# First mixture of a four-layer graph and expert kernel: sixteen row and result buffers, four of weights, plans with tiles on partitions, paddings issued one per tile, late gate weights formed by VectorE

## The chip, the cores and the metric

The kernel runs on one core of a Trainium2 chip, as one program with one launch. The metric is the device time of that launch in microseconds (us). The core has TensorE (PE in the profile, its weight loads PEld), VectorE (DVE), ScalarE (ACT), GpSimd (POOL) and the queue of SyncE (SP). Each engine works through its own instructions in order and waits on semaphores.

## What is computed

Four blocks, each added to its input `x` of 64 graphs with 128 nodes and 128 features. The change touches the second one, a mixture of experts with two experts for each node:

```python
x = x + _L0_gnn_ref(_layernorm(x), adj, ...)      # graph attention, 8 heads
x = x + _L0_ffn_ref(_layernorm(x), ...)           # first mixture: 16 experts, hidden 256
x = x + _L1_gnn_ref(_layernorm(x), adj, ...)      # three recurrent graph layers
x = x + _L1_ffn_ref(_layernorm(x), ...)           # second mixture: 8 experts, hidden 512

# _L0_ffn_ref
probs = softmax(x @ gate_w + gate_b); top_probs, top_idx = top_k(probs, 2)
top_probs = top_probs / sum(top_probs)
hidden = silu(x @ w1[e]) * (x @ w2[e]);  expert_out = hidden @ w3[e]
out = sum over the two chosen e of top_probs * expert_out
```

## The kernel before

**Groups.** The 64 graphs are worked as 16 groups of four (`G13`, `G14`, `G15` are the last three). In the attention each step of `attention_steps` works on five groups at once, at five stages; the last stage (S) is the gate of the first mixture: logits, the two largest (`choose_first`, `choose_second`), the rank of each node within its expert (`ranks`), the slot of each node's row in DRAM (`pick_slots`), the gate weights (`weights`, four GpSimd operations after ScalarE's exponential `gap_exp`), the node's number (`number`) and eight scatters of rows to DRAM (`send`, L681: one indirect DMA for each graph and choice).

**Tiles.** A mixture then reads those rows back in tiles of 128 rows that belong to one expert; the first mixture has 144 tiles, the second 136. Which expert and which row a tile has is worked out on the chip (`plan_tiles`: tiles of each expert; `plan_table`, L1617 to L1628: from these, on one partition, the expert `tile_expert` and first row `tile_row` of every tile). The first mixture has two plans. The first needs only the first 12 groups and gives 80 tiles (`TA`); VectorE forms it in the last attention step. The second gives the other 64 and is formed in the middle of the first tiles. At the end of each expert's rows there is a block of padding rows (`nobody`), which SyncE writes (`pads`, L489): 16 of them in the first mixture, one after the other, ahead of the load of tile 44.

**The pipeline of tiles.** `tile_steps` runs step s on every engine; a step works on several tiles at different stages, written `t.back(n)` for the tile n steps ago. In step s of the first mixture:
- SyncE (L516) loads tile s into one of eight buffers of `x_tile`, after the result of tile s-8 has landed in DRAM (`x_tile` also holds the destination numbers that the result's scatter reads).
- TensorE transposes tile s-1 (L987), multiplies tile s-2 by the expert's `w1` and `w2` (L997, eight records) and tile s-4 by `w3` (L1008, four records).
- ScalarE copies the transposed tile s-1 (L1265) and applies silu to tile s-2 (L1271).
- VectorE copies the expert's weights for tile s-1 to a place that matmuls can read with a fixed address (L1688, `w_nows`, two buffers: it waits until the matmuls of tile s-3 are done), multiplies silu with the other half for tile s-2 (L1700, `hidT`), and copies the result of tile s-4 from PSUM (L1711, `y_tile`, four buffers: it waits until the scatter of tile s-8 has landed).
- GpSimd scatters the result of tile s-5 to DRAM (L723, one indirect DMA).

The first 32 to 48 steps are written out, each with a piece of other work (`lead`) in front: the end of the attention and the gates of the last groups, on every engine. All the other steps are loops with eight tiles in a turn. After the last result has landed, the recurrent block fetches the results (`wide<-pairs`), and its first instruction on VectorE is L1731.

Of the kernel before, what the change touches and what calls it, by code (L numbers as in the profile page):

```python
# [70 lines left out]
class Tile:  # L71


    def __init__(self, i, off):
        self.i, self.off, self.g, self.m = i, off, i * 8 + off, off % 8

    def back(self, n, T):

        if isinstance(self.g, int) and not 0 <= self.g - n < T:
            return None  # L80
        return Tile(self.i, self.off - n)

    def uses(self, n):

        return self.i * (8 // n) + self.off // n + 1
# [25 lines left out]
def two_layers(nc, x, adj, gat_w, gat_a1, gat_a2, gat_emb, gat_gamma, gat_beta, gate0_w, gate0_b, w1, w2, w3,  # L111
               gru_w, w_ih, w_hh, b_ih, b_hh, gate1_w, gate1_b, v1, c1, v2, c2, out):
    with ExitStack() as ctx:
# [71 lines left out]
        def by_graph(t):  # L185
# [37 lines left out]
        hidT = wide[:, 4:8, :]  # L223
        w_nows = [pair(18), pair(12)]
        y_tile = one(8).rearrange("p (k d) -> p k d", k=4)
# [6 lines left out]
        skip = sb("skip", [P, E0])  # L232
        expert_f = sb("expert_f", [1, T0])
# [55 lines left out]
        m_count, m_pad, m_padded, m_trash, m_table, m_chain = (  # L289
            sem(n) for n in ("m_count", "m_pad", "m_padded", "m_trash", "m_table", "m_chain"))  # L290
# [45 lines left out]
        def tile_steps(eng, T, work, ahead=8, lead=None, cut=None, join=None):  # L336
# [4 lines left out]

            for s in range(ahead):
                if lead:
                    lead(s)
                work(Tile(0, s), T)
            if cut:
                with eng.Fori(ahead // 8, cut // 8) as i:
                    for c in range(8):
                        work(Tile(i, c), T)
                if join:  # L350
                    join()
            with eng.Fori((cut or ahead) // 8, T // 8) as i:
                for c in range(8):
                    work(Tile(i, c), T)
            for s in range(T, T + 6):
                work(Tile(0, s), T)
# [55 lines left out]
        count_banks = [small[:, Q * E0:(Q + 1) * E0], tp3[:, 2 * Q * E0:(2 * Q + 1) * E0], small[:, 0:E1]]  # L412

# [17 lines left out]
        def _(sp):  # L431
# [46 lines left out]
            def mixture(k):  # L478
# [3 lines left out]
                def pads():  # L482

                    sp.wait_ge(m_pad, k + 1)
                    if k == 0:
                        sp.wait_ge(s_nobody, 1)
                    for e in range(E):
                        row = sp.value_load(pad_i[0:1, e:e + 1], min_val=0, max_val=E * CAP - P)
                        sp.dma_start(rows[k][bass.ds(row, P), :], nobody[:, e, :]).then_inc(m_padded, 16)  # L489

                def lead(s):
                    if s == 44:
# [1372 lines left out]
```

## Time and profile before

| | us |
|---|---|
| three runs | 1640.63, 1642.13 (median), 1644.06 |
| the profiled execution: its own time | 1642.87 |
| its span, first to last instruction | 1641.0 |
| busy: TensorE, VectorE, ScalarE, GpSimd | 1319.3, 1004.5, 790.4, 745.6 |
| mean granted TensorE clock, as a share of full speed | 0.928 |
| first tile's transpose in the first mixture, last tile's | 469.27, 767.24 |

Times below are us from the span's start. The profile is one execution, so a stage's length in it is good to about as much as the three runs differ. The span lies 1.9 us below the execution's own time, and the execution's own time 0.7 above the median. A busy TensorE is not TensorE at its peak, since matmuls overlap and their ends are modelled; the distance between the starts of two tiles tells more.

### The profile page before, as it was taken

To read this page: it belongs to the slowest core of one execution; us is meant where nothing else is said; L and a number is where in the kernel's file an instruction comes from. 1 tells how busy PE (TensorE), PEld (TensorE's weight loads), DVE (VectorE), ACT (ScalarE), POOL (GpSimd) and SP (SyncE) were. 2 spreads that over 40 slices of the span, in tenths; PEclk is the share of its full clock that TensorE was granted. 3 is DMA by queue.
4 is the path that set the end of the run, shared out by engine and by line. 5 is a ranking of instruction groups with operands and counts; after the bars stand their busy time and mean duration, and the time that the engine had idled before them with its cause. 6 is when DMAs were issued, how large, how long until landed. Compare 5 with 4: busy or idle time off the path is not lost.

```text
span 1641.0 us, 38746 instructions
## 1 busy us (share of the span) xinstructions
PE 1319.3 (80%) x9444; PEld 1040.5 (63%) x9475; DVE 1004.5 (61%) x3325; ACT 790.4 (48%) x1869; POOL 745.6 (45%) x926
## 2 busy tenths in 40 slices
PE   4999999999867759997589888888891399999930
PEld 1777777777766658897245555555551399999930
DVE  3477878787865636665367777777764344444445
ACT  3566666666543223333355555555551255555510
POOL 3126565656566635555000534463445454545420
PEclk9999999999989879999699999999995699999975
DMA  5401111110012222223300101110000122222246
GB/s 151 141 29 35 47 34 45 33 45 21 21 42 66 68 67 80 77 80 112 108 26 27 40 28 43 47 39 26 17 24 28 58 67 67 67 65 68 65 128 204
DMA packets 117578, 99.96 MB, mean 61 GB/s; under 512 B 16737, under 2 KB 106369, under 8 KB 117505
## 3 DMA queue, kind: packets, MB, share of 16 engines
q1 hardware_dynamic: 86288, 49.20, 11.0%
q0 software_dynamic: 17568, 37.31, 6.9%
q10 hardware_dynamic: 13648, 12.58, 2.5%
q8 instruction: 32, 0.52, 0.1%
q14 instruction: 42, 0.34, 0.1%
HBM read 55.95 MB, written 43.09 MB: 60 GB/s over the span
## 4 chain that ended last, share of the span: by engine, by line
PE 40%; DVE 17%; issue 12%; POOL 12%; DMA 9%; ACT 6%; SPq 2%; DVEq 1%; another core or an unknown queue 0%; ACTq 0%; POOLq 0%
PE ring L997 9%; PE heads L1008 9%; POOL rows L681 6%; DMA pairs<-wide,x_tile 3%; PE small L997 3%; DMA wide<-pairs 3%; DVE stats L1396 2%; DMA x_tile<-rows 2%; PE ring L1062 2%; PE tp L987 2%; POOL rstd L649 2%; PE ring L1064 2%; PE ring L1063 2%; PE heads L856 2%; DVE xs L1731 1%
## 5 line engine op out<-in xcount | busy, mean ns | idle before, releaser
L723 POOL DMA_INDIRECT pairs<-wide,x_tile x280 | 275.8, 985 | 274.5 <-DVE wide L1713 137.9
L681 POOL DMA_INDIRECT rows<-yg,slot_u x256 | 258.1, 1008 | 103.2 <-issue 63.9
L997 PE MATMUL ring<-wide 128*128 128x128 f32 x1680 | 238.8, 286 | 8.7 <-DVE wide L1688 5.3
L1008 PE MATMUL heads<-w_sb,wide 128*128 x1664 | 234.6, 278 | 0.4 <-DVE wide L1711 0.4
L997 PEld LDWEIGHTS ring<-wide 128*128 128x128 f32 x1680 | 209.7, 196 | 20.1 <-issue 9.1
L1008 PEld LDWEIGHTS heads<-w_sb,wide 128*128 128x128 f32 x1664 | 211.6, 195 | 0.8 <-issue 0.7
L1688 DVE COPY wide<-w_sb 128x512 f32 x280 | 121.4, 434 | 144.5 <-PE ring L997 59.3
L1283 ACT ACTIVATE wide<-ring,c_cols 128x128 f32<-128x128 f32 x408 | 116.1, 369 | 86.4 <-PE ring L997 84.4
L856 PE MATMUL heads<-values_all,wide 128*128 128x128 f32 x1024 | 143.4, 284 | 0.1
L987 PE MATMUL tp<-ident,x_tile 128*128 128x128 f32 x280 | 82.6, 295 | 59.0 <-DMA x_tile<-rows 54.8
L856 PEld LDWEIGHTS heads<-values_all,wide 128*128 128x128 f32 x1024 | 126.1, 194 | 0.3 <-issue 0.3
L819 PE MATMUL ring<-sel,s_parts 80*128 80x128 bf16 x1024 | 123.4, 220 | 0.0
L1163 ACT ACTIVATE ring<-ring 128x512 f32<-128x512 f32 x128 | 74.2, 580 | 89.3 <-PE ring L819 87.8
L819 PEld LDWEIGHTS ring<-sel,s_parts 80*128 80x128 bf16 x1024 | 90.3, 98 | 22.9 <-issue 5.2
L751 POOL TENSOR_TENSOR rstd<-var_eps,minus_half 128x4 f32<-128x4 f32 x16 | 16.5, 1034 | 188.2 <-DVE var_eps L1748 188.2
L1731 DVE SCALAR_TENSOR_TENSOR xs<-wide,gate_all,xs 128x128 f32 (+1 forms) x256 | 73.3, 347 | 45.8 <-DMA wide<-pairs 41.0
L649 POOL TENSOR_TENSOR rstd<-var_eps,minus_half 128x4 f32<-128x4 f32 x48 | 52.7, 1098 | 87.6 <-DVE var_eps L1463 87.2
L997 PE MATMUL small<-wide 128*128 128x128 f32 x560 | 81.1, 290 | 11.3 <-issue 10.8
L1760 DVE SCALAR_TENSOR_TENSOR wide<-small,gru_b,wide 128x512 f32<-128x512 f32 x48 | 35.9, 749 | 85.7 <-ACT wide L1301 85.7
L987 PEld LDWEIGHTS tp<-ident,x_tile 128*128 128x128 f32 x280 | 40.8, 146 | 70.2 <-issue 57.6
L1536 DVE TENSOR_REDUCE rowmax<-ring 128x4 f32<-128x512 f32 x64 | 44.3, 693 | 66.7 <-remote 49.1
L1124 ACT ACTIVATE yg<-xs,shift,rstd 128x256 f32 (+1 forms) x128 | 66.3, 589 | 39.0 <-POOL shift L744 32.3
(234 smaller groups left out, 2802.8 us busy)
## 6 DMA issues: line engine op xcount, KB each, us to landing
x_tile<-rows SPq DMA_DIRECT2D x280, 66.0 KB, 1.8
wide<-pairs SPq DMA_DIRECT2D x16, 512.0 KB, 3.9
wide<-pairs ACTq DMA_DIRECT2D x16, 512.0 KB, 4.4
pairs<-wide,x_tile POOLq DMA_INDIRECT x280
xs<-in_x_dram SPq DMA_DIRECT2D x16, 256.0 KB, 3.0
adj_in<-in_adj_dram SPq DMA_DIRECT2D x16, 256.0 KB, 3.4
w_sb<-in_L_ffn_w_dram SPq DMA_DIRECT2D x2, 2048.0 KB, 13.9
rows<-yg,slot_u POOLq DMA_INDIRECT x256, 2.3
```

The source lines that it names most:

```text
L649: pool.tensor_tensor(rstd3[:, :], var_eps3[:, :], minus_half[:, :], ALU.pow).then_inc(gates[k]["rstd"], 1)
L681: pool.indirect_dma_start(rows[layer], bass.IndirectOffsetOnAxis(ap=slot_u[:, G.b, q, k:k + 1], axis=0), yg[:, G.b, q, k, :], None).then_i ...
L723: pool.indirect_dma_start(results[k], bass.IndirectOffsetOnAxis(ap=x_tile[:, a.m, D:D + 1].bitcast(U32), axis=0), y_tile[:, a.m % 4, :], N ...
L819: return pe.matmul(bank[:, cols], s_parts[0:KP, G.b, cols], sel[0:KP, H + h, :], start=False, stop=stop, skip_group_check=again)
L856: ins = pe.matmul(heads[:, q // 2, c:c + P], probs[:, h % 2, q * P:(q + 1) * P], values_all[:, G.b, v:v + P], start=True, stop=True, skip_ ...
L987: pe.transpose(xT_bank(a, k), x_tile[:, a.m, 0:D], ident[:, :]).then_inc(t_["xTp"], 1)
L997: ins = pe.matmul(bank[:, c * P:(c + 1) * P], w_nows[k][:, a.m % 2, c * P:(c + 1) * P], xT_tile[:, a.m % 4, :], start=True, stop=True)
L1008: ins = pe.matmul(bank, hidT[:, a.m % 4, c * P:(c + 1) * P], w_out[:, bass.ds(e, 1), c, :], start=(c == 0), stop=(c == C - 1))
L1163: act.activation(bank, bank, ACT.Relu, scale=1.0 / SLOPE - 1.0).then_inc(p_relu, 1)
L1283: ins = act.activation(hidT[:, a.m % 4, cols], h_banks[a.m % 4][:, cols], ACT.Gelu, bias=c1_cols[:, bass.ds(e * (H1 // P) + c, 1)])
L1688: dve.tensor_copy(w_nows[k][:, a.m % 2, :], w_in[:, bass.ds(e, 1), :].rearrange("p a h -> p (a h)")).then_inc(t_["w"], 1)
L1731: ins = dve.scalar_tensor_tensor(x_of(q), got[:, G.b, q, k, :], weight(G, q, k), x_of(q), ALU.mult, ALU.add)
```

## The change

All of it is in the first mixture, apart from the function for the second's plan, which keeps its form.

- **Buffers.** `x_tile` and `y_tile` get 16 buffers each, `w_nows` gets four. SyncE's load of tile s now waits for the scatter of tile s-16, and VectorE's copy of a result for the scatter 16 tiles earlier. VectorE copies the weights of tile s in step s, one step earlier than before. A loop turn has 16 tiles. Since the landing semaphores are still eight for loads and four for scatters, two waits are new: SyncE waits for the load of tile s-8 before it issues tile s, and GpSimd waits for the landing of scatter a-4 before it issues scatter a.
- **Paddings.** The 16 padding writes are issued one ahead of each of the loads 40 to 55.
- **Plans.** The table is formed with a tile on each partition: `plan_columns` (nine short VectorE operations, ten in the second plan), two TensorE transposes that turn the two columns into rows (`table_rows`), and two VectorE copies from PSUM (`plan_rows`).
- **Gate weights** of `G13` to `G15`, which GpSimd formed in its lead, are formed by VectorE (steps 2, 7 and 21). GpSimd's `number` and the sends of `G13` and `G14` move by a step or three.
- **Moved.** TensorE's transposes of the recurrent weights (`gru_weights`) go from steps 27 and 30 to 8 and 10, ScalarE's copies of them from 28 and 31 to 9 and 11.

```diff
-        x_tile = sb("x_tile", [P, 8, DR])
+        x_tile = sb("x_tile", [P, 16, DR])
...
-        w_nows = [pair(18), pair(12)]
-        y_tile = one(8).rearrange("p (k d) -> p k d", k=4)
+        w_nows = [wide[:, 16:20, :], pair(12)]
+        y_tiles = [wide[:, 6:10, :].rearrange("p a (k d) -> p (a k) d", d=D),
+                   one(8).rearrange("p (k d) -> p k d", k=4)]
+        Y_BUFS, W_BUFS = (16, 4), (4, 2)
...
# SyncE
+                    if 40 <= s < 40 + E0:
+                        pad(s - 40)
...
-                        if not early(a, 8):
-                            sp.wait_ge(t_["out"][a.m % 4], 16 * (a.uses(4) - 2))
+                        if not early(a, a.W):
+                            sp.wait_ge(t_["out"][a.m % 4], 16 * (a.uses(4) - a.W // 4))
+                        if a.W > 8 and not early(a, 8):
+                            sp.wait_ge(t_in[a.m % 8], 16 * (a.uses(8) - 1))
...
-                    tile_steps(sp, T, work, 48, lead, TA, all_sent)
+                    tile_steps(sp, T, work, 16, 64, lead, TA, all_sent)
...
# GpSimd
-                if s in (0, 10, 24):
-                    G = {0: G13, 10: G14, 24: G15}[s]
-                    weights(G, 0)
+                if s in (0, 8, 24):
+                    G = {0: G13, 8: G14, 24: G15}[s]
                     number(G, 0)
...
-                for G, at in ((G13, (0, 1, 3, 5)), (G14, (11, 14, 17, 20)), (G15, (25, 28, 31, 34))):
+                for G, at in ((G13, (0, 2, 3, 4)), (G14, (9, 12, 15, 18)), (G15, (25, 28, 31, 34))):
...
                         pool.wait_ge(t_["y"], a.g + 1)
+                        if a.W > 8 and not early(a, 4):
+                            pool.wait_ge(t_["out"][a.m % 4], 16 * (a.uses(4) - 1))
...
# TensorE
+                    if h == 3 and A and isinstance(A.g, int) and A.g == NG - 1:
+                        table_rows(0, TA)
...
+            def table_rows(part, T):
+                pe.wait_ge(m_cols, part + 1)
+                for j in range(2):
+                    ins = pe.transpose(row_banks[part][:, j * T:(j + 1) * T], table_t[0:T, j:j + 1], ident[0:T, 0:T])
+                ins.then_inc(m_rows, 1)
...
# VectorE
                     if h == 1 and A and isinstance(A.g, int) and A.g == NG - 1:
-                        planner(0)
+                        plan_tiles(0, 0, TA)
+                        plan_columns(0)
+                    if h == 3 and A and isinstance(A.g, int) and A.g == NG - 1:
+                        plan_rows(0, 0, TA)
...
+            def plan_rows(part, lo, T):
+
+                dve.wait_ge(m_rows, part + 1)
+                dve.tensor_copy(tile_expert[:, lo:lo + T], row_banks[part][:, 0:T])
+                dve.tensor_copy(tile_row[:, lo:lo + T], row_banks[part][:, T:2 * T]).then_inc(m_table, 1)
...
+            def weights(G):
+
+                ch = Chain(dve, w_chain, 3, G.g)
+                dve.wait_ge(g_egap, G.g + 1)
+                at = graphs(gate_all, G.g)
+                ch.step(dve.tensor_scalar(wsum[:, :], egap[:, :], 1.0, None, ALU.add))
+                ch.step(dve.reciprocal(wgt[:, :, 0], wsum[:, :]))
+                dve.tensor_copy(at[:, :, 0], wgt[:, :, 0])
+                ch.step(dve.tensor_tensor(at[:, :, 1], wgt[:, :, 0], egap[:, :], ALU.mult))
...
-                if s == 24:
+                if s == 21:
+                    weights(G15)
+                if s == 23:
                     plan_tiles(0, 1, T0 - TA)
-                if s == 28:
-                    plan_table(0, 1, T0 - TA, TA, (10, 16))
+                if s == 26:
+                    plan_columns(1)
+                if s == 29:
+                    plan_rows(1, TA, T0 - TA)
...
-                    a = t.back(1, T)
+                    a = t.back(k, T)
                     if a:
                         e = dve.value_load(tile_expert[0:1, bass.ds(a.g, 1)], min_val=0, max_val=E - 1)
-                        if not early(a, 2):
-                            dve.wait_ge(t_["hp"], a.g - 1)
+                        if not early(a, W_BUFS[k]):
+                            dve.wait_ge(t_["hp"], a.g + 1 - W_BUFS[k])
```

## Rows read from the trace of the kernel before

**Rows 1.** Windows: length, busy of PE, PEld, DVE, ACT, POOL, clock, DMA, GB/s
```profile
469.30:558.50 89.20, 61.02 (x421) 56.41 (x421) 53.96 (x179) 31.41 (x83) 55.85 (x64) 0.84 0.19 56
558.50:580.60 22.10, 19.85 (x158) 18.11 (x156) 12.88 (x37) 8.02 (x25) 13.62 (x14) 1.00 0.27 80
...
597.80:767.20 169.40, 162.53 (x1287) 151.60 (x1288) 103.00 (x294) 64.04 (x198) 93.18 (x98) 0.98 0.27 77
```

**Rows 2.** Timeline of SyncE's queue, 540 to 605: start, length, what
```profile
577.97 17.15 SPq L489 DMA_DIRECT2D rows<-nobody  x16
```

**Rows 3.** Timeline of TensorE, 540 to 605 (in brackets: idle before, releaser)
```profile
597.80 0.47 PE L987 MATMUL tp<-ident,x_tile 128*128 128x128 f32 x1 [17.17 <-DMA x_tile<-rows]
```

**Rows 4.** Chain of waits, longest pieces: start, length, what
```profile
676.41 2.40 DMA pairs<-wide,x_tile
679.63 1.82 DMA x_tile<-rows
```

**Rows 5.** Timeline of VectorE, three stretches: the operations of a tile step
```profile
488.92 0.43 DVE L1688 COPY wide<-w_sb 128x512 f32 x1
...
489.60 0.28 DVE L1711 COPY wide<-heads 128x128 f32<-128x128 f32 x1
...
661.70 0.43 DVE L1688 COPY wide<-w_sb 128x512 f32 x1 [0.45 <-PE small L997]
...
662.51 0.28 DVE L1711 COPY wide<-heads 128x128 f32<-128x128 f32 x1
663.13 0.43 DVE L1688 COPY wide<-w_sb 128x512 f32 x1 [0.34 <-issue]
```

**Rows 6.** Timeline of TensorE, 653 to 664 and 692 to 696
```profile
662.23 1.13 PE L997 MATMUL ring<-wide 128*128 128x128 f32 x8
...
692.23 0.27 PE L987 MATMUL tp<-ident,x_tile 128*128 128x128 f32 x1
...
693.68 0.27 PE L987 MATMUL tp<-ident,x_tile 128*128 128x128 f32 x1
```

**Rows 7.** Groups, TensorE, 1320 to 1540: count | busy, mean ns | idle
```profile
L987 PE MATMUL tp<-ident,x_tile 128*128 128x128 f32 x109 | 30.5, 280 | 0.2 <-DMA x_tile<-rows 0.2
```

**Rows 8.** Waits, 466 to 560: who, for whom, us in total, times, longest
```profile
PE small L997 <- issue: 10.6, 4, 3.3
PE tp L987 <- DMA x_tile<-rows: 6.2, 3, 3.4
PE ring L997 <- DVE wide L1688: 5.3, 3, 2.4
```

**Rows 9.** Timeline of VectorE: first and last operation of each table, one before
```profile
445.47 0.17 DVE L1600 TENSOR_TENSOR taken<-taken,tiles_f 128x16 f32<-128x16 f32 x1
445.68 1.48 DVE L1617 TENSOR_TENSOR wide<-tile_no,ends 1x1280 f32<-1x1280 f32 x1
...
454.70 0.23 DVE L1628 TENSOR_TENSOR tile_row<-expert_f,start_f 1x80 int32<-1x80 f32 x1
...
541.89 1.20 DVE L1617 TENSOR_TENSOR wide<-tile_no,ends 1x1024 f32<-1x1024 f32 x1
...
548.16 0.21 DVE L1628 TENSOR_TENSOR tile_row<-expert_f,start_f 1x64 int32<-1x64 f32 x1
```

**Rows 10.** Timeline of TensorE, 438 to 466: the last step's attend of head 2
```profile
452.25 1.11 PE L856 MATMUL heads<-values_all,wide 128*128 128x128 f32 x8
```

**Rows 11.** Timeline of GpSimd: a `weights`, its `number`, a scatter
```profile
463.93 0.21 POOL L658 TENSOR_TENSOR wsum<-egap,ones_q 128x4 f32<-128x4 f32 x1
...
466.05 0.20 POOL L674 COPY yg<-pair_no 128x8 uint32<-128x8 uint32 x1 [0.19 <-POOL gate_all L667]
...
505.41 0.96 POOL L723 DMA_INDIRECT pairs<-wide,x_tile  x1 [0.31 <-issue]
```

**Rows 12.** Groups, 596 to 770, GpSimd: count | busy, mean ns | idle
```profile
L723 POOL DMA_INDIRECT pairs<-wide,x_tile x99 | 95.0, 960 | 91.7 <-DVE wide L1711 50.4 <-issue 41.3
```

**Rows 13.** Chain of waits, 766 to 792: the last scatter
```profile
776.46 6.11 DMA pairs<-wide,x_tile
```

More of the change, by code:

```diff
@@ L334, in attention_steps, with tile_steps @@
                 step(Group(g // 2, g % 2))
-        def tile_steps(eng, T, work, ahead=8, lead=None, cut=None, join=None):
+        def tile_steps(eng, T, work, W=8, ahead=None, lead=None, cut=None, join=None):
+            ahead = ahead or W
             for s in range(ahead):
@@ L344, in tile_steps @@
                     lead(s)
-                work(Tile(0, s), T)
+                work(Tile(0, s, W), T)
             if cut:
-                with eng.Fori(ahead // 8, cut // 8) as i:
-                    for c in range(8):
-                        work(Tile(i, c), T)
+                with eng.Fori(ahead // W, cut // W) as i:
+                    for c in range(W):
+                        work(Tile(i, c, W), T)
                 if join:
                     join()
-            with eng.Fori((cut or ahead) // 8, T // 8) as i:
-                for c in range(8):
-                    work(Tile(i, c), T)
+            with eng.Fori((cut or ahead) // W, T // W) as i:
+                for c in range(W):
+                    work(Tile(i, c, W), T)
             for s in range(T, T + 6):
-                work(Tile(0, s), T)
+                work(Tile(0, s, W), T)
         def recurrence_steps(eng, work):
@@ L480, in mixture, with pad, lead @@
                 t_ = tiles[k]
-                def pads():
-                    sp.wait_ge(m_pad, k + 1)
-                    if k == 0:
-                        sp.wait_ge(s_nobody, 1)
[L487 to L492, printed above, removed]
-                        pads()
+                def pad(e):
+                    row = sp.value_load(pad_i[0:1, e:e + 1], min_val=0, max_val=E * CAP - P)
+                    sp.dma_start(rows[k][bass.ds(row, P), :], nobody[:, e, :]).then_inc(m_padded, 16)
+                def lead(s):
+                    if s == 40:
+                        sp.wait_ge(m_pad, 1)
+                        sp.wait_ge(s_nobody, 1)
+                    if 40 <= s < 40 + E0:
+                        pad(s - 40)
                 def all_sent():
@@ L506, in mixture @@
                 else:
-                    pads()
+                    sp.wait_ge(m_pad, 2)
+                    for e in range(E):
+                        pad(e)
                     all_sent()
@@ L724, in work @@
                             results[k], bass.IndirectOffsetOnAxis(ap=x_tile[:, a.m, D:D + 1].bitcast(U32), axis=0),
-                            y_tile[:, a.m % 4, :], None).then_inc(t_["out"][a.m % 4], 16)
+                            y_tiles[k][:, a.m % Y_BUFS[k], :], None).then_inc(t_["out"][a.m % 4], 16)
                 if k == 0:
-                    tile_steps(pool, T0, work, 40, lead)
+                    tile_steps(pool, T0, work, 16, 48, lead)
                 else:
@@ L1012, in mixture @@
                 if k == 0:
-                    tile_steps(pe, T, work, 32, lead, TA, all_planned)
+                    tile_steps(pe, T, work, 16, 32, lead, TA, all_planned)
                 else:
@@ L1287, in mixture @@
                 if k == 0:
-                    tile_steps(act, T, gated, 32, lead)
+                    tile_steps(act, T, gated, 16, 32, lead)
                 else:
@@ L1814, in _ @@
             recurrence_steps(dve, recurrence)
-            planner(1)
+            plan_tiles(1, 0, T1)
+            plan_table(T1)
             plan_chain.end()
```

111 lines of the change are left out of this document (65 added, 46 removed).

## The prediction, made before the changed kernel was run

> **What bounds the kernel now.** I read the page first. TensorE is busy most of the span, but the slices between 440 and 800 us are uneven, and there the change works. So I cut the first mixture with the windows view at TensorE's transposes of tile 32 and tile 143 and at the one long gap [rows 1]. Three stages come out. In the first, 469.3 to 558.5, 32 tiles pass, 89.2/32 = 2.79 us each, with the last groups' gates and the second plan between them. Then tiles pass at 1.6 to 1.7 us until 580.6. From 597.8 to 767.2 it is 99 tiles at 169.4/99 = 1.71 us. Between them TensorE stands still.
>
> The still time has one cause. SyncE's queue spends 577.97 to 595.12 on 16 padding writes, 17.15/16 = 1.07 each [rows 2], and no load is issued meanwhile; TensorE then has waited 17.17 us for a tile's rows [rows 3].
>
> The pace of 1.71 I compare with what TensorE can do. Twice in a row nothing is late, and two transposes stand 693.68 - 692.23 = 1.45 us apart [rows 6]: that is the floor. Two things hold it above that. The chain of waits goes again and again through a scatter and the load that it lets go [rows 4]: a scatter starts at 676.41, is down 2.40 later, SyncE issues the load at 679.63, it lands 1.82 later. That is 5.0 us out of the 8 x 1.71 = 13.7 us in which a buffer of `x_tile` goes round. And the weight copy is just late: one ends at 661.70 + 0.43 = 662.13 [rows 5], the matmuls that read it start at 662.23 [rows 6]. With two buffers, copy, matmuls, silu product and result copy follow each other in a ring of two tiles.
>
> In the first stage the waits view shows TensorE held three ways [rows 8]: 10.6 us under "issue" (four waits, in the timeline each ending with a weight copy, so VectorE was late; the view names no releaser), 5.3 us openly for the weight copy, 6.2 us for rows. VectorE is late because gate work and the plan stand ahead of the copy in its queue. The clock is 0.84 there and 1.00 or 0.98 later [rows 1]; a TensorE that pauses gets a lower clock after it, which makes these waits dearer than their length.
>
> **The change part by part.** *First plan.* The table now takes 454.93 - 445.68 = 9.25 us on VectorE [rows 9]. After the change: nine short operations at 445.68 - 445.47 = 0.21, 1.9 us, so the columns are there at about 447.6. But the rows are asked for by TensorE behind its attend of head 2, whose records end at 453.36 [rows 10]; with two small transposes and two copies VectorE goes on at about 454.3. Nine microseconds become 0.6, because VectorE then waits for TensorE. Bounds: nothing, and 3 us if less work on VectorE also lets the other engines' heads pass sooner. I take 0.5.
>
> *Lead stage.* VectorE is busy 54.0 us in it [rows 1]. A tile step occupies it 0.43 + 0.42 + 0.28 = 1.13 (the 0.42 is L1700, between the two operations of [rows 5]), so 31 steps are 35.0 and the other work is 18.9. Of that the second table goes, 548.37 - 541.89 = 6.5 [rows 9]; ten column operations (2.1) and two copies (0.4) come, and three `weights` with five operations at about 0.2 each, 3 x 0.9 = 2.7. New: 17.6. A step on VectorE takes at least 489.60 - 488.92 = 0.68 from weight to result copy and 663.13 - 662.51 = 0.62 to the next weight copy [rows 5], 1.30 together. So if VectorE never waited the stage would take 31 x 1.30 + 17.6 = 57.9 us. That is the lower end. The upper end: nothing but the shorter work counts, 89.2 - (18.9 - 17.6) - 3 = 85. What lies between is how far TensorE can go on while VectorE does gate work. Before, the copy that TensorE reads in step s+1 was made in VectorE's step s, behind that step's lead; now it is made in step s-1. So TensorE has two steps in hand while VectorE is in a lead, 2.9 us instead of 1.45. The lead pieces are 1 to 4 us long, so most of a piece is now covered, not all of it, and ScalarE's table loads and the gate chain (transposes, logits, choice, rank, each on another engine) stay. The ten or so pieces save up to 1.45 each: 15, and the 6.2 us for rows go too, partly the same time. I take 71 us for the stage, the middle of 58 and 85: a gain of 18.
>
> GpSimd in that stage: a scatter takes 0.96 and the gap before the next is 0.31 [rows 11], 1.27. It loses three `weights` of 466.05 - 463.93 = 2.1, which were in front of sends. From its first scatter at about 483 it has 143 results, 16 sends and 4 us of small things: 159 x 1.27 + 4 = 206, so it could be done at 689. It falls behind by a few tiles in the lead stage, which 16 buffers hold, and catches up later. It doesn't bound my sum, but it bounds any hope beyond it.
>
> *Paddings.* SyncE needs about 1.07 for a padding and about as much for a load, 2.2 for a tile against TensorE's 1.5. Over 16 tiles it loses 11 us. In front of them it is ahead: a load goes out when the scatter 16 tiles earlier is down, which is one buffer round of 13.7 minus issue and landing of the load (0.8 + 1.8, [rows 4]) = 11 us after that tile's transpose, while 16 tiles take 16 x 1.5 = 24 us; with 1.8 to land, 24 - 11 - 2 = 11 us are in hand, and more in the lead stage's slow tiles. 11 against 11 or more: the hole of 17.2 goes. If cover is short by GpSimd's lag, a stall of up to 8 comes back.
>
> *Pace.* With 16 buffers a tile's round of 13.7 us stands against 16 x 1.45 = 23, so no load is late; with the copy made a step earlier, the ring takes three tiles instead of two (3.1 us for 3) and isn't late either. VectorE's 1.30 and GpSimd's 1.27 (with one more wait; SyncE has one more too) lie under 1.45. TensorE's floor is left, plus what loops cost. The second mixture tells that: there no row is late (0.2 us idle for 109 tiles), a tile has 17 matmul records against 13 here, and it takes 220/109 = 2.02 [rows 7] where 17/13 x 1.45 = 1.90. That is 6% over, some of it missing records and some the turn of its loop. I take 1.52 here. Tiles 32 to 143 now take 767.2 - 558.5 = 208.7; after: 111 x 1.52 = 168.7. Gain 40, the hole's 17 in it. Bounds: 1.47 gives 45.5, 1.65 gives 25.5.
>
> *End.* The last scatter starts at 776.46, 9.2 after the last transpose, and needs 6.11 to land [rows 13], beside the next weights' load. With 16 result buffers it needn't wait for earlier landings; its own landing stays. Gain 2, between 0 and 4. The moved `gru_weights` and sends change no sum: about 1 us each, in steps that have cover of 2.9.
>
> *A rule against it.* GpSimd's scatters now meet more VectorE copies. In the loop 99 scatters average 960 ns with a weight copy of every tile beside them [rows 12]; the one of [rows 11], in the lead, has 0.96 too. The Trainium skill (SBUF — State Buffer, section "SBUF: two separate sides", its warning on the "DVE blocks DMA" trap) says that GpSimd can't write descriptors while VectorE runs an fp32 copy from SBUF to SBUF in its two-port mode. By that rule each scatter would be late by up to a copy, and the pace would be GpSimd's at about 1.7, no gain in the loop; by the row it is 1.27. Here trace and rule differ, and I go by the trace.
>
> **Sum.** 0.5 + 18 + 40 + 2 = 60.5. The profiled execution took 1642.9 with 1.9 around its span: 1582.4. The median of the runs is 0.7 lower: 1581.7, say 1582.
>
> **The rivals.** *The pace stays near 1.65.* GpSimd's and SyncE's new waits, or a slower step in the longer turn, keep the loop there. For it: VectorE's step is 1.30, only 0.15 under the floor, and it starts each step after TensorE's. Against it: the two-tile ring was tight and still gave 1.5 at times. 111 x 0.13 = 14.4 more: 1596.
>
> *The lead stage keeps its length.* The order of gate pieces, fixed step by step across engines, holds it rather than the copies. For it: only 22 us of TensorE's waits are named there [rows 8]. Then it is 85, 14 more: 1596. Both together: 1610.
>
> *The paddings still starve TensorE*, 8 us: 1590.
>
> *Better.* The lead takes 60 and the pace is 1.48: 11 + 4.4 less, 1566. GpSimd's bound of 689 + 9 for the first mixture's end forbids much more.
>
> *Slower.* GpSimd's new wait for the landing of scatter a-4 sets the pace: landing/4 for a tile. Landings of 2.40 [rows 4] make it harmless; 6.11, as at the end [rows 13], gives 1.53, no loss. From 483 to 776 a tile now takes 293/143 = 2.05; so only a landing over 8.2 us makes the kernel slower. At 9 it would be 2.25, 143 x 0.2 = 29 more than before: 1671. Nothing in the trace comes near 9 in this stage.
>
> *Nothing happens:* the copies and rows were late only because something else was. The 17.2 us hole speaks against it; it would be within 0.2%, 1642.
>
> A rule of the Trainium skill (Runtime: NRT & Kernel Launch, instruction fetch mechanics) says that a taken branch whose target isn't in the fetched window costs a fetch. No run here shows its price; a turn of 16 tiles has more to fetch again but half the branches, so it has no term.
>
> **Chances and range.** Forecast (1572 to 1590) 0.56; pace 0.12; lead 0.12; both 0.04; better 0.09; slower 0.04; nothing 0.03. The paddings' stall is inside the first. The range from the pace and lead rivals' far side to the better case holds all but 0.15: 1564 to 1606. A difference under 0.2%, about what runs of this kernel can tell from none, would be 3.3 us. Faster by more than that 0.93, within 0.03, slower 0.04.
>
> **What the profile after would show.** Right: SyncE's paddings alternate with loads and TensorE has no gap over 3 us after tile 32; transposes stand 1.45 to 1.6 apart; tile 32's transpose comes at about 540, tile 143's at about 708; VectorE's first `plan_rows` starts at about 454, after an idle time for TensorE's transposes; GpSimd's scatters follow the result copies by more than 0.8 us in the lead stage and again by 0.8 later. Wrong: a GpSimd wait released by an earlier scatter's landing, a TensorE that waits for rows near tiles 45 to 56, a pace over 1.6, or a tile 32 later than 550.

## The result and the profile after

The changed kernel takes 1584.51 us (median of four runs, 1582.87 to 1585.53) against 1642.49 in the same comparison: a ratio of 0.9646, 95% interval 0.963 to 0.9663, 58.0 us faster. The profiled execution took 1584.86 with a span of 1583.1. In a later comparison, on chip 3, the same kernel gave 1584.49, and a ratio of 0.9624 (0.9602 to 0.9646), since the kernel before ran at 1645.59 there. The experiments below are therefore set against 1584.5 in their absolute time. They ran on three chips: 1, 2, 4 and 10 on chip 11, 5, 6, 8 and 9 on chip 1, 3, 7 and 11 on chip 3. The unchanged kernel stood beside the last group only. On the other two chips the versions nearest to it, 10 and 9, took 1584.97 and 1585.22, so a difference of a microsecond or two says nothing.

The windows view of the changed kernel, cut at TensorE's transposes of tiles 0, 32, 44, 55 and 143, answers to [rows 1]:

```profile
core 0: us, PE busy (x) PEld busy (x) DVE busy (x) ACT busy (x) POOL busy (x), PEclk, DMA share, GB/s
468.60:538.30 69.70, 58.54 (x424) 53.26 (x425) 50.52 (x193) 31.13 (x83) 45.27 (x48) 0.89 0.24 68
538.30:555.80 17.50, 17.50 (x159) 17.48 (x158) 12.35 (x36) 7.87 (x25) 13.54 (x14) 1.00 0.33 95
555.80:581.20 25.40, 18.79 (x146) 16.66 (x144) 12.52 (x36) 7.28 (x23) 18.05 (x19) 1.00 0.37 105
581.20:710.60 129.40, 129.39 (x1144) 128.56 (x1145) 91.01 (x262) 57.14 (x176) 83.93 (x87) 1.00 0.32 91
```

Of the last row read the first two numbers: 129.39 us busy out of 129.40. TensorE is never idle there. 88 tiles pass in it, 1.47 each. Two stages are still short of work. The lead stage in the first row is busy for 58.5 of 69.7 us, at a clock of 0.89. The row above the last is the stage of the paddings: 18.8 busy of 25.4, for 11 tiles.

The cause in the paddings' stage stands in the timeline of SyncE's queue (L494 is a padding, L528 a load) and in that of TensorE at the same time:

```profile
570.04 0.33 SPq L528 DMA_DIRECT2D x_tile<-rows  x1
571.14 0.35 SPq L494 DMA_DIRECT2D rows<-nobody  x1
572.32 0.33 SPq L528 DMA_DIRECT2D x_tile<-rows  x1
573.41 0.36 SPq L494 DMA_DIRECT2D rows<-nobody  x1
574.59 0.33 SPq L528 DMA_DIRECT2D x_tile<-rows  x1
```

```profile
572.02 0.32 PE L1010 MATMUL tp<-ident,x_tile 128*128 128x128 f32 x1 [0.57 <-DMA x_tile<-rows]
...
574.30 0.32 PE L1010 MATMUL tp<-ident,x_tile 128*128 128x128 f32 x1 [0.57 <-DMA x_tile<-rows]
```

Loads stand 574.59 - 572.32 = 2.27 apart, and so do the transposes (2.28). Each transpose has waited for its rows. The load that is issued at 572.32 is read at 574.30: nothing is in hand any more.

VectorE at the first plan, its timeline (compare [rows 9]):

```profile
447.16 0.15 DVE L1645 SCALAR_TENSOR_TENSOR table_t<-start_t 128x1 f32<-128x1 f32 x1
453.82 0.23 DVE L1651 CAST tile_expert<-small 1x80 int32<-1x80 f32 x1 [6.52 <-PE small L948]
453.98 0.22 DVE L1652 CAST tile_row<-small 1x80 int32<-1x80 f32 x1
454.13 0.20 DVE L1508 TENSOR_TENSOR lg<-tp,gate_bias 128x64 f32<-128x64 f32 x1
```

GpSimd's scatters where the copies come at TensorE's floor, grouped by line, from 581.2 to 710.6 (compare [rows 12]), and the chain behind the last tile (compare [rows 13]):

```profile
L736 POOL DMA_INDIRECT pairs<-wide,x_tile x87 | 83.9, 965 | 45.7 <-issue 40.6 <-DVE wide L1768 5.1
```

```profile
719.56 6.01 DMA pairs<-wide,x_tile
...
725.66 6.20 DMA wide<-pairs
...
731.88 1.15 DVE xs L1788 x4
```

Tile by tile, from the starts of TensorE's transposes in the timelines (us):

| stage | before | after | gain | forecast |
|---|---|---|---|---|
| start to tile 0 | 469.27 | 468.59 | 0.7 | 0.5 |
| tiles 0 to 32 | 89.26 | 69.68 | 19.6 | 18 |
| tiles 32 to 143 | 208.71 | 172.34 | 36.4 | 40 |
| tile 143 to the first fetched result (789.86; 731.88) | 22.62 | 21.27 | 1.3 | 2 |
| sum | | | 58.0 | 60.5 |

### The profile page after: what moved, and what is told of

It is laid out like the page before. It is cut to its first block, busy times and chain, and to the rows that moved or that the text cites. A ratio compares the mean times of both kernels' runs of the same rounds, so it can differ in the third digit from the quotient of the medians.

```text
span 1583.1 us, 38746 instructions
## 1 busy us (share of the span) xinstructions
PE 1301.4 (82%) x9448; PEld 1030.7 (65%) x9479; DVE 992.4 (63%) x3339; ACT 790.9 (50%) x1869; POOL 743.1 (47%) x914
## 4 chain that ended last, share of the span: by engine, by line
PE 45%; DVE 17%; POOL 13%; issue 11%; ACT 6%; DMA 5%; DVEq 1%; SPq 1%; ACTq 0%; another core or an unknown queue 0%; POOLq 0%
PE ring L1020 10%; PE heads L1031 10%; POOL rows L693 6%; PE small L1020 3%; DMA wide<-pairs 3%; DVE stats L1419 2%; PE ring L1085 2%; POOL rstd L661 2%; PE ring L1087 2%; PE tp L1010 2%; PE heads L869 2%; PE ring L1086 2%; DMA pairs<-wide,x_tile 2%; DVE xs L1788 1%; ACT yg L1147 1%
## 5 line engine op out<-in xcount | busy, mean ns | idle before, releaser
L1020 PE MATMUL ring<-wide 128*128 128x128 f32 x1680 | 234.4, 283 | 5.2 <-DVE wide L1745 3.5
L1186 ACT ACTIVATE ring<-ring 128x512 f32<-128x512 f32 x128 | 74.2, 580 | 89.3 <-PE ring L832 89.1
L1193 ACT ACTIVATE wide<-ring 128x512 f32<-128x512 f32 x128 | 75.6, 590 | 10.9 <-PE ring L856 2.4
L1770 DVE TENSOR_TENSOR wide<-heads,c_rows 128x128 f32<-128x128 f32 x136 | 39.6, 291 | 64.1 <-PE heads L1031 61.3
```

The costliest lines, as they stand in the source:

```text
L1020: ins = pe.matmul(bank[:, c * P:(c + 1) * P], w_nows[k][:, a.m % W_BUFS[k], c * P:(c + 1) * P], xT_tile[:, a.m % 4, :], start=True, stop=True)
```

## The experiments

All start from the changed kernel and alter one thing, unless they say otherwise. The table has what each took (median) and its stages; "44 to 56" is the stage of the paddings. The stages are those of the one profiled execution, whose own time stands beside the median: for experiment 2 it lies 6.2 us above the median, for 1 it is 2.6 above, for 9 it is 3.3 below.

| kernel | median | profiled | to 0 | 0 to 32 | 32 to 44 | 44 to 56 | 56 to 143, per tile |
|---|---|---|---|---|---|---|---|
| before | 1642.49 | 1642.87 | 469.3 | 89.3 | 39.3 | 22.3 | 1.691 |
| changed | 1584.51 | 1584.86 | 468.6 | 69.7 | 17.5 | 26.9 | 1.470 |
| changed, second time | 1584.49 | 1584.49 | 468.1 | 69.7 | 17.5 | 26.9 | 1.471 |
| 1. two weight buffers | 1602.56 | 1605.11 | 466.4 | 80.4 | 19.6 | 22.4 | 1.580 |
| 2. eight row buffers | 1622.84 | 1629.06 | 466.7 | 79.8 | 28.5 | 25.3 | 1.729 |
| 3. four result buffers | 1584.95 | 1584.10 | 468.1 | 69.9 | 23.6 | 19.5 | 1.470 |
| 4. paddings on ScalarE | 1576.96 | 1577.03 | 466.8 | 69.7 | 17.9 | 19.1 | 1.460 |
| 5. paddings in a block | 1593.40 | 1592.53 | 468.8 | 69.6 | 32.2 | 20.2 | 1.470 |
| 6. old tables | 1588.42 | 1587.68 | 469.7 | 77.1 | 17.4 | 20.0 | 1.465 |
| 7. old tables, paddings on ScalarE | 1584.69 | 1584.29 | 469.8 | 77.0 | 17.9 | 18.0 | 1.467 |
| 8. gate weights on GpSimd | 1604.94 | 1606.48 | 468.2 | 66.7 | 18.6 | 28.3 | 1.468 |
| 9. plan's transposes earlier | 1585.22 | 1581.95 | 465.2 | 68.8 | 17.6 | 27.7 | 1.470 |
| 10. second mixture, four weight buffers | 1584.97 | 1585.34 | 469.0 | 69.7 | 17.5 | 27.5 | 1.469 |
| 11. both 4 and 9 | 1575.65 | 1575.65 | 467.7 | 70.1 | 17.7 | 17.9 | 1.462 |

"To 0" moves by 3 us between kernels whose code up to there is the same, so nothing under that can be read from it.

**1. Two weight buffers.**

```diff
-        Y_BUFS, W_BUFS = (16, 4), (4, 2)
+        Y_BUFS, W_BUFS = (16, 4), (2, 2)
...
-                    a = t.back(k, T)
+                    a = t.back(1, T)
```

> The changed kernel with two weight buffers in the first mixture in place of four, and the copy of a tile's weights one step later, as before the change; all else as changed. Theory A (my prediction's: the weight copy in a ring of two tiles held both the lead stage and the pace): from tile 56 to 143 the pace goes from 1.45 to 1.55-1.6, 9 to 13 us, and the lead stage from tile 0 to tile 32 gets 8 to 12 us longer: 1602 to 1609 against 1584.5. Rival B (rows were all that held it, so sixteen row buffers do the work alone): within 3 us, 1584 to 1588.

Measured 1602.56, 18 us more. Theory A: the lead stage is 10.7 longer, the pace from tile 56 is 1.580, (1.580 - 1.470) x 87 = 9.6, and the paddings' stage gives 4.5 back. B is out. Note how this reads in the windows view: from 590 to 720 TensorE is busy for 128.8 of 130.0 us in this kernel too, at 1.58 a tile. A busy share near one doesn't show that TensorE is at its floor; the distance between tiles does.

**2. Eight row buffers.**

```diff
-                        if not early(a, a.W):
-                            sp.wait_ge(t_["out"][a.m % 4], 16 * (a.uses(4) - a.W // 4))
+                        if not early(a, 8):
+                            sp.wait_ge(t_["out"][a.m % 4], 16 * (a.uses(4) - 2))
...
-                        sp.dma_start(x_tile[:, a.m, :], rows[k][bass.ds(row, P), :]).then_inc(
+                        sp.dma_start(x_tile[:, a.m % 8, :], rows[k][bass.ds(row, P), :]).then_inc(
```

(TensorE's transpose and GpSimd's scatter take the same index.)

> The changed kernel with eight row buffers in place of sixteen: the load of tile s waits for the scatter of tile s-8; four weight buffers, sixteen result buffers, paddings one per tile and turns of sixteen tiles stay. Theory A (rows set part of the pace, and GpSimd's lag of up to 10.8 us behind the result copies, which sixteen buffers hold, now holds TensorE): the lead stage and the tiles to 44 get 6 to 10 us longer, the tiles 44 to 55 stay near 2.3 each, the pace from tile 56 goes to 1.5-1.6 (4 to 13 us): 1598 to 1608. Rival B (weights did it all): within 3 us, 1584 to 1588.

Measured 1622.84, 38 us more: A's mechanism, but outside its range, 1.6 times its upper end of 23.5. The pace is 1.729, although there are four weight buffers. The chain of waits of this kernel from 653.2 to 678.1 shows why (pieces left out are matmuls, ScalarE and the engines' own issue times):

```profile
653.23 2.91 DMA pairs<-wide,x_tile
...
657.10 3.00 DMA x_tile<-rows
...
660.21 0.33 PE tp L1010
...
662.43 0.12 DVE wide L1768
...
663.38 2.23 DMA pairs<-wide,x_tile
...
666.44 3.00 DMA x_tile<-rows
...
669.56 0.33 PE tp L1010
...
673.07 2.33 DMA pairs<-wide,x_tile
...
676.23 1.77 DMA x_tile<-rows
...
678.12 0.33 PE tp L1010
```

The three loads are those of tiles 90, 95 and 100: five apart, not eight. In the step in which TensorE transposes tile 90 it finishes tile 87, and the scatter of 87 frees the buffer of 95. If tile 90 comes late, the result of 87 comes late behind it, and with it the load of 95. So the ring has only five tiles of time: 5 x 1.45 = 7.3 us for 666.44 - 657.10 = 9.3. With sixteen buffers it is 13 x 1.45 = 18.9.

**3. Four result buffers.**

```diff
-        Y_BUFS, W_BUFS = (16, 4), (4, 2)
+        Y_BUFS, W_BUFS = (4, 4), (4, 2)
```

> The changed kernel with four result buffers in place of sixteen: VectorE's copy of result s waits for the landing of scatter s-4. Theory A (the 10.7 us by which scatters fall behind result copies are held by the sixteen buffers; with four, VectorE waits and so does TensorE; landings of 2.4 us in a ring of 4 x 1.45 = 5.8 us): the lead stage 4 to 8 us longer, part of it given back in tiles 44 to 56, the pace after them 1.47 as before: 1586 to 1592. Rival B (result buffers also set the pace, 1.55 or more): 1593 or more. Rival C (nothing): 1584 to 1586.

Measured 1584.95, C by the time, but the stages say otherwise: tiles 32 to 44 take 6.1 longer, and tiles 44 to 56 take 7.4 less. The stall that the waits view names in 538 to 562 is VectorE's for a scatter's landing:

```profile
DVE wide L1768 <- DMA pairs<-wide,x_tile: 6.6, 3, 2.6
```

It costs nothing in the total. That fits experiments 6 and 7 below: what a stage loses ahead of the paddings comes back in them, since loads are late there anyway. Four result buffers without paddings on SyncE were not run, so whether they would cost there isn't shown.

**4. Paddings from ScalarE's queue.**

```diff
 # SyncE's lead: nothing at steps 40 to 55
 # ScalarE's lead
+                if s == 40:
+                    act.wait_ge(m_pad, 1)
+                    act.wait_ge(s_nobody, 1)
+                if 40 <= s < 40 + E0:
+                    row = act.value_load(pad_i[0:1, s - 40:s - 39], min_val=0, max_val=E0 * CAP - P)
+                    act.dma_start(rows[0][bass.ds(row, P), :], nobody[:, s - 40, :]).then_inc(m_padded, 16)
```

(ScalarE's first 64 steps are written out for it instead of 32.)

> The sixteen paddings are issued from ScalarE's queue in its steps 40 to 55 instead of SyncE's; nothing else. Theory A (the 9.4 us that tiles 44 to 55 take beyond 1.45 each are SyncE's time, 1.1 for a padding and 1.1 for a load, 2.27 a tile): the stall goes, tiles 44 to 55 take 16 to 18 us instead of 25.4, and the kernel 1575 to 1578. Rival B (loads are late because GpSimd, 10.8 us behind the result copies, lets buffers go late): the stall only halves, 1580 to 1582, and the loads of tiles 44 to 55 wait for scatters. Rival C (ScalarE, which has about 0.5 us free in a tile, can't take a value load and an issue in each tile): the stall moves to ScalarE, 1582 to 1586.

Measured 1576.96, A: 7.5 us less. Tiles 44 to 56 take 19.1 instead of 26.9. The waits view gives TensorE's whole idle time for rows in 554 to 574; in the changed kernel, 555.8 to 581.2, it is the second line:

```profile
PE tp L1006 <- DMA x_tile<-rows: 0.5, 1, 0.5
```

```profile
PE tp L1010 <- DMA x_tile<-rows: 6.6, 11, 0.9
```

The padding writes are the same data in the same steps, so it is SyncE's time that was short and not the transfers.

**5. Paddings in one block** ahead of load 44, as before the change.

```diff
-                    if s == 40:
+                    if s == 44:
...
-                    if 40 <= s < 40 + E0:
-                        pad(s - 40)
+                        for e in range(E0):
+                            pad(e)
```

> The changed kernel with its sixteen paddings in one block ahead of the load of tile 44, as before the change, instead of one ahead of each of the loads 40 to 55. Theory A (interleaving is worth something: it spreads the same 17 us of SyncE over tiles whose loads have a lead): TensorE stands still once for 10 to 14 us near tile 44, at most 3 to 5 us worse than the changed kernel, 1586 to 1590. Rival B (SyncE loses the same 17 us either way, and what is in hand is the same sixteen buffers): within 2 us, 1583 to 1586. Rival C (a block costs the whole 17 us and a lower clock after it): 1592 or more.

Measured 1593.40, 8.9 more; A's and B's numbers are missed, C's holds though its hole is 14.5 and not 17:

```profile
570.66 0.47 PE L1010 MATMUL tp<-ident,x_tile 128*128 128x128 f32 x1 [14.50 <-DMA x_tile<-rows]
```

A block takes 1.1 us of SyncE for each padding while no tile is loaded. One by one, a padding and a load take 2.27 while TensorE uses up 1.45, so each padding costs 0.82: over sixteen, 4.5 us less. The rest is behind the hole, where the transpose at 570.66 takes 0.47 and not 0.27 to 0.32, and tiles 44 to 56 take 20.2 and not 12 x 1.45 = 17.4. TensorE has the lower of its two clocks there, 0.50, as the windows view shows:

```profile
568.00:574.00 6.00, 3.34 (x16) 3.35 (x17) 0.69 (x2) 0.70 (x3) 0.00 (x0) 0.50 0.24 57
```

The eleven short waits of the changed kernel left it at 1.00.

**6. Old tables** (both plans formed on one partition, as before).

```diff
-                        plan_columns(0)
-                    if h == 3 and A and isinstance(A.g, int) and A.g == NG - 1:
-                        plan_rows(0, 0, TA)
+                        plan_table(0, 0, TA, 0, (6, 17))
...
-                if s == 26:
-                    plan_columns(1)
-                if s == 29:
-                    plan_rows(1, TA, T0 - TA)
+                if s == 28:
+                    plan_table(0, 1, T0 - TA, TA, (10, 12))
```

> The changed kernel with both plans' tables formed on one partition as before the change (9.25 us of VectorE in the first plan, 6.5 in the second at step 28); buffers, paddings and gate weights stay as changed. Theory A (by my terms): first plan 0.5, and in the lead stage 6.5 less 2.5 of VectorE, partly covered by four weight buffers: 1 to 4 us slower, 1586 to 1589. Rival B (VectorE in the last attention step and at step 28 sets the path): 9 to 13 us slower, 1594 to 1598. Rival C: nothing.

**7. Old tables and paddings from ScalarE's queue**, edits 6 and 4 together.

> The old one-partition plan tables together with paddings from ScalarE's queue. With the old tables alone the stage of tiles 0 to 32 took 7.4 us longer and tiles 44 to 56 took 6.9 less, so the kernel lost only 3.9. Theory A (the tables' gain is real and was given back to SyncE's 2.2 us a tile for padding and load, which pins tile 56 whatever comes before): with the paddings gone from SyncE the old tables cost the whole, 7 to 9 us against 1577, 1584 to 1586. Rival B (the gain is given back to GpSimd's lag): 2 to 4 us, 1579 to 1581.

(With `table_rows` gone from TensorE in both.)

Measured 1588.42 and 1584.69. In 6 the lead stage is 7.4 longer. TensorE stands still once for 5.1 us, until VectorE is through the table and the weight copy behind it, and its granted clock from 541 to 546 is 0.64. Tiles 44 to 56 then take 6.9 less, and tile 143 comes 241.9 us after tile 0, against 242.0 in the changed kernel: within the tiles the whole 7.4 is given back. The median is still 3.9 above the changed kernel's, inside A's range. Of this the profiled execution shows 2.8, 1.2 ahead of tile 0 and 1.8 behind tile 143, and the 1.8 is explained by none of these runs. In 7, where SyncE is free of paddings, the tiles take 240.5 against 233.7 in experiment 4, so 6.9 stay, and the time is 7.7 above experiment 4. So the new tables are worth 7 to 8 us, and with the paddings on SyncE half of it (by the medians) or nearly all (by the tiles) was lost again.

**8. Gate weights on GpSimd.**

```diff
                 if s in (0, 8, 24):
                     G = {0: G13, 8: G14, 24: G15}[s]
+                    weights(G, 0)
...
-                if s == 2:
-                    weights(G13)
```

(and the same for `G14` and `G15`.)

> The changed kernel with the gate weights of the groups 13 to 15 formed by GpSimd again (2.1 us each in front of sends) instead of VectorE (0.9 each). Theory A (GpSimd, back to back from 528 to 577, is late for tiles 40 to 56, and 3 x 2.1 us more make it later): 3 to 6 us slower, 1588 to 1591, with TensorE waiting for rows longer than 9.4 us between tiles 44 and 55. Rival B (VectorE's 2.7 us in the lead stage weigh as much): within 1.5 us.

Measured 1604.94, 20 us more, for a reason that neither theory had. The first mixture isn't slower: the lead stage is 3.0 shorter, tiles 32 to 44 take 1.1 and the paddings' stage 1.4 longer, and tile 143 comes at 709.6 against 710.6. By these stages B holds. The loss lies behind them: 18.8 us between the first fetched result and the second mixture's first tile, where the code is unchanged, and 3.6 from there to the end. VectorE's timeline in the recurrent block of this kernel, then of the changed one:

```profile
957.70 0.19 DVE L1514 SCALAR_TENSOR_TENSOR lg<-first,lg 128x32 f32<-128x32 f32 x1
961.07 0.69 DVE L1805 TENSOR_TENSOR xs<-xs,wide 128x512 f32 x1 [3.18 <-issue]
```

```profile
957.61 0.19 DVE L1513 SCALAR_TENSOR_TENSOR lg<-first,lg 128x32 f32<-128x32 f32 x1
958.48 0.70 DVE L1810 TENSOR_TENSOR xs<-xs,wide 128x512 f32 x1 [0.69 <-DVE lg L1513]
```

VectorE stands at the same instruction for 3.1 to 3.2 us, waiting for nothing that the profile shows, in three turns of a loop (at 957.9, 1019.1 and 1080.3); in the changed kernel it is 0.7 each time. TensorE stops behind it and its granted clock falls. The windows view behind the first stall and from 1050 to 1100, this kernel first:

```profile
966.00:972.00 6.00, 6.00 (x20) 3.93 (x21) 4.56 (x24) 0.83 (x2) 5.06 (x5) 0.56 0.17 56
1050.00:1100.00 50.00, 40.90 (x167) 24.23 (x166) 31.03 (x107) 23.38 (x44) 18.51 (x25) 0.90 0.12 39
```

```profile
966.00:972.00 6.00, 6.00 (x26) 3.28 (x25) 4.30 (x18) 1.96 (x3) 4.75 (x6) 1.00 0.17 56
1050.00:1100.00 50.00, 46.36 (x202) 27.41 (x201) 39.32 (x132) 27.66 (x51) 22.52 (x31) 0.97 0.10 32
```

The three stalls are longer than the changed kernel's waits by 7.4 us in all. Between 914 and 1135 the two kernels move apart by 17.4, so some 10 us more come with the stalls. The lower clock is part of that; how much of it wasn't separated.

The page's queues, this kernel first, then the changed one:

```profile
q14 instruction: 60, 0.49, 0.1%
```

```profile
q14 instruction: 45, 0.37, 0.1%
```

Every other kernel of the study has 45 or 46 there, and the one before 42. Fifteen packets more for instructions, in a kernel with twelve VectorE operations fewer ahead of the loop (3327 against 3339 on the pages): where the loop lies in the program has changed, not what it does. The Trainium skill (Runtime: NRT & Kernel Launch, section "Instruction fetch mechanics") says that a taken branch whose target isn't in the fetched window costs a fetch. The three stalls, one a turn, and the 15 packets fit that, at some 3 us a time. No run moved the code alone, so this cause is argued, not shown.

**9. The plan's two transposes** ahead of head 1 instead of head 3.

```diff
-                    if h == 3 and A and isinstance(A.g, int) and A.g == NG - 1:
+                    if h == 1 and A and isinstance(A.g, int) and A.g == NG - 1:
                         table_rows(0, TA)
```

> TensorE's two small transposes for the first plan are moved from ahead of head 3 to ahead of head 1 in the last attention step, nothing else. In the changed kernel VectorE had the columns at 447.3 and waited for TensorE until 453.8. Theory A (what the shorter first plan could have given was held back by this wait): VectorE's choose_first comes 2 to 6 us earlier than 454.1, and the first tile 1 to 4 us, 1581 to 1584. Rival B (the last attention step ends by TensorE and ScalarE, not by VectorE): no difference, 1584 to 1585. Rival C (TensorE now waits for the columns itself): 1585 to 1588.

Measured 1585.22, no difference by time. In its timeline the rows come at once, and VectorE then waits for the gate's logits:

```profile
445.23 0.15 DVE L1645 SCALAR_TENSOR_TENSOR table_t<-start_t 128x1 f32<-128x1 f32 x1
446.05 0.23 DVE L1651 CAST tile_expert<-small 1x80 int32<-1x80 f32 x1 [0.68 <-PE small L948]
446.21 0.22 DVE L1652 CAST tile_row<-small 1x80 int32<-1x80 f32 x1
450.00 0.23 DVE L1508 TENSOR_TENSOR lg<-tp,gate_bias 128x64 f32<-128x64 f32 x1 [3.57 <-PE tp L888]
```

From the last column to the first choice it is 4.8 us instead of 454.13 - 447.16 = 7.0, and to the first tile 20.0 instead of 21.4. One wait was behind the other, and 1.4 us can't be told by a time. (A's two signs, a first choice 4.1 us and a first tile 3.4 us earlier than in the changed kernel, are there, but 1.9 of each lies ahead of the last column, where VectorE's code is the same.)

**10. The second mixture with four weight buffers**, its copy a step earlier.

```diff
-        w_nows = [wide[:, 16:20, :], pair(12)]
+        w_nows = [wide[:, 16:20, :], wide[:, 12:16, :]]
...
-        Y_BUFS, W_BUFS = (16, 4), (4, 2)
+        Y_BUFS, W_BUFS = (16, 4), (4, 4)
```

> In the second mixture alone: four weight buffers and the copy one step earlier, as the change does in the first. It tests the step by which I took 1.52 and not 1.45 as the new pace: I put the second mixture's excess of 6% over 17 matmul records by 1.45/13 (2.02 against 1.90 us a tile) down to missing records and loop turns. Theory A (it is the late weight copy there too, so my allowance was wrong): 2.02 goes to 1.90-1.93 a tile over 136 tiles, 12 to 16 us, 1569 to 1573. Rival B (turns and the matmuls themselves): within 2 us of 1584.5.

Measured 1584.97, B. It takes 2.0 us a tile as before, so the weight copy isn't what sets it. TensorE is busy all of the time, in the changed kernel too, whose window this is:

```profile
1300.00:1400.00 100.00, 99.94 (x853) 96.39 (x852) 45.85 (x150) 57.16 (x202) 51.17 (x51) 1.00 0.24 67
```

**11. Both 4 and 9.** Run beside the unchanged kernel:

> The changed kernel once more, unchanged, on the chip of this call, so that the others of the call have it beside them. Expected 1583 to 1588; a time outside would say that chips differ by more than the differences that the single edits are read from.

> Both edits that gained in the profile together: paddings from ScalarE's queue (tiles 44 to 56 took 19.1 us instead of 26.9) and the plan's transposes ahead of head 1 (the first tile 20.0 us after the plan's columns instead of 21.4). Theory A (each lies on the path of its own stage): 7.8 + 1.4 = 9.2 us under the changed kernel, 1574 to 1577. Rival B (an earlier first tile only makes GpSimd's lag longer and is given back): 7 to 8 us, 1576 to 1578.

1575.65 (1575.18 to 1576.83) against 1584.49 (1583.08 to 1585.29), 8.8 us less; to the kernel before the ratio is 0.9572 (0.9551 to 0.9594). This is the fastest version, and nearly all of its gain is edit 4's (1576.96); A and B can't be told apart.

## Why the prediction was right

**What bounds the kernel.** The order of the readings held: both rows and weights were late in the loop. Eight row buffers put back alone cost 38 us, two weight buffers 18, together with the paddings' block (9) and the tables (4, or 8 without paddings on SyncE) more than the 58 of the whole. So the parts overlap; I take it that the slowest ring hides the other, as no run put both back. What I had too small was the rows. I set 5.0 us of landing and load against a round of 13.7, eight tiles. Experiment 2 shows a ring of five.

**First plan**, 0.5: measured 0.7, within what runs differ by here. That VectorE then waits for TensorE is in the trace, 6.52 us of it. Experiment 9 shows that even without this wait the gain stays near 2, since the logits come next.

**Lead stage**, 18: measured 19.6, tile 32 at 538.3 for a forecast of about 540. The mechanism is shown: two steps in hand are worth 10.7 (experiment 1) where I had 15, the rows 10.1 (2) where I had 6.2. The size is partly luck: 71 was the middle of a wide range, 58 to 85, and these two terms erred in opposite directions. For the plan's table I had 6.5 - 2.5 = 4.0 of VectorE's time and the runs say 7.4, as TensorE stops behind it and gets a lower clock after (0.64 in experiment 6). For the gate weights on VectorE I had 2.7 us of cost (for four operations a group, not the five of the text), and the lead stage is 3.0 shorter without them: the term held. From tile 32 to 56 GpSimd without them gives 2.5 back (experiment 8), so this part of the change brings nothing.

**Paddings**, "11 against 11 or more: the hole of 17.2 goes": half wrong. The hole went, but 26.9 - 12 x 1.45 = 9.5 us of it came back over eleven tiles that each wait for rows, 6.6 of it as idle time in the waits view. The step that failed is the 11 us in hand. The text named the condition, GpSimd's lag, and didn't apply it. Load 40 goes out at 543.1 and its tile is read at 550.0; less 1.9 to land, 5.0 are in hand. GpSimd had come out of the lead stage 10.8 us behind (tile 32's copy at 544.7, its scatter at 555.6), and works without a pause (VectorE's copy, then GpSimd):

```profile
544.70 0.28 DVE L1768 COPY wide<-heads 128x128 f32<-128x128 f32 x1
...
551.21 1.20 POOL L736 DMA_INDIRECT pairs<-wide,x_tile  x1 [0.30 <-issue]
552.71 1.15 POOL L736 DMA_INDIRECT pairs<-wide,x_tile  x1 [0.30 <-issue]
554.17 1.08 POOL L736 DMA_INDIRECT pairs<-wide,x_tile  x1 [0.31 <-issue]
555.55 0.96 POOL L736 DMA_INDIRECT pairs<-wide,x_tile  x1 [0.30 <-issue]
```

At 0.82 lost a tile, 5.0 us last six tiles. Tile 45 is the first that waits, and there the lag acts once more. Its load needs the buffer of tile 29, whose scatter starts at 551.21, and SyncE's waits from 550 to 556 have it:

```profile
SPq L527 <- DMA pairs<-wide,x_tile: 1.0, 1, 1.0
```

Behind it SyncE waits for a landing only once, for 0.3 us: from there on its own 2.27 a tile is the limit. Experiments 3, 4, 6 and 7 show the consequence: what the stages before gain is given back here, in part or whole, as long as SyncE writes the paddings.

**Pace**, 1.52: the term that was mis-sized. It is 1.470, 1.45 in most steps and 1.5 to 1.8 in two to four of each sixteen. I had taken the second mixture's excess of 6% over a count of records as a cost of loops that would hold here too; experiment 10 shows that the weight copy doesn't make its 2.0 us, and a TensorE that is busy for 99.94 of 100 us suggests that they are its own. In the first mixture the slow steps, once in each turn, cost 0.02 a tile. Over 111 tiles this is 5.5 us better than forecast, and it hides more than half of the paddings' 9.5. So 40 was forecast and 36.4 came, by two errors of opposite sign. That the total came within 3 us of the forecast is to that extent luck.

**End**, 2: measured 1.3, but not for the reason given. With four result buffers (experiment 3) this stage takes 730.23 - 708.95 = 21.3 us, as with sixteen, so they aren't worth anything here. Most of the 1.3 is the fetch behind the last landing, 6.20 us against 7.19 before, whose chain has

```profile
782.65 7.19 DMA wide<-pairs
```

Why it is shorter is open.

**The rule against it** would have made the pace 1.7. With a weight copy in every tile 87 scatters average 965 ns; from 543 to 555 single ones take 1.08 to 1.20, and one at 489.89 takes 1.35. No more than that could be laid to it.

**The rivals.** A pace of 1.65 and a lead stage of unchanged length didn't come. The paddings' rival, a stall of 8 us, did, as part of a right total. GpSimd's new wait for landings shows in the paddings' stage, with 2.7 us in nine times, none over 0.3. In experiment 4 it waits 3.7 us in twelve times and TensorE is hardly held at all, so it costs nothing that can be seen.

**The signs.** Of those named as right, tile 32, tile 143, `plan_rows`, the alternation and the missing gap over 3 us came true; 1.45 to 1.6 between transposes fails from tile 44 to 55, where it is 1.9 to 2.7. Of those named as wrong two came: a GpSimd wait for an earlier landing, and a TensorE that waits for rows near tiles 45 to 56. The second is the failed step above.

## What to carry to other kernels

A ring of n buffers has n tiles of time less the distance, in tiles, between the tile that an in-order engine starts in a step and the tile that it finishes there (three here: it transposes tile 90 and finishes tile 87); take that off before dividing. A queue that must do extra work for some tiles pins the tiles behind it at its own rate, and gains made ahead of it are lost there until the extra work moves to a queue with time to spare. Take the floor of a loop from its own undisturbed steps, not from another loop by counting instructions.

## What was not expected of the hardware

A kernel whose loop has the same code, behind twelve VectorE operations fewer and twelve GpSimd operations more, lost 20 us: VectorE stood three times for 3.1 to 3.2 us at one instruction without a wait, TensorE's clock was 0.56 behind the first of these stalls, and the instruction queue moved 60 packets instead of 45 (experiment 8). That the place of the loop in the program is the cause is argued, not shown. An edit of five or ten instructions is best judged by its own stage in the trace, since the total may hold this as well.
